# Another order of the opening and of the attention prologue in a two-layer adaLN transformer kernel

### What does this kernel compute?

```python
x = L0_attn_x                                       # (1, 1024, 256)
mod = (silu(L0_c) @ L0_wmod).reshape(1, 6, 1, 256)  # six modulation rows
sa, ca, ga, sb, cb, gb = (mod[:, i] for i in range(6))
h = layernorm(x) * (1 + ca) + sa                    # eps 1e-5
# attention, 16 heads of 128, causal
q = rope(h @ wq)                                    # (1, 1024, 16, 128)
c_kv = h @ w_down                                   # latent, (1024, 128)
k, v = split(c_kv @ w_up); k = rope(k)
out = softmax(mask(q @ k.T * 128 ** -0.5)) @ v
x = x + ga * (out @ wo)                             # ga, gb pass a floor of 0.25 first
h = layernorm(x) * (1 + cb) + sb
x = x + gb * moe(h)
...                                                 # a second layer of the same kind
```

### Which lines change?

In the opening: VectorE takes the statistics of the first four rows ahead of the modulation columns; ScalarE runs a square root on `eps` once ahead of them; of each four rows ScalarE norms two and GpSimd two, with scale 1/std and bias -mean/std; the low part of the columns is one subtraction by VectorE; the modulation row product 0 (shift and scale of the first norm, used as columns only) is left out, and product 1 runs ahead of the turns; the modulation weights come in three loads; the copies and the turns of the latent stand in another order. In the prologue: GpSimd does two rope sums and then two low parts; ScalarE's copies have another order. The semaphore `norm_sems.h` is no longer raised by the opening, and its later counts are lowered by that. `finish_modulation` adds 1 to the second scale row alone; these small edits and the declarations of semaphores are left out below.

```diff
...
-        std, rstd, neg_mean, cols = sb("op_std", [P, NT]), sb("op_rstd", [P, NT]), sb("op_neg", [P, NT]), sb("op_cols", [P, 2, KD])
+        std, rstd, nmr, cols = sb("op_std", [P, NT]), sb("op_rstd", [P, NT]), sb("op_nmr", [P, NT]), sb("op_cols", [P, 2, KD])
+        table_set = sb("op_table_set", [P, 1])
+        w_loaded = [sem(f"w{n}_loaded") for n in range(3)]
...
                                  allow_slow_non_contiguous=True).then_inc(c_loaded, 16)
                 wmod_d = src["L0_wmod"].rearrange("(k p) n -> p k n", p=P)
                 x_d = src["L0_attn_x"].rearrange("o (n p) d -> p (o n) d", p=P)
-                sp.dma_start(wmod[:, :, 0:512], wmod_d[:, :, 0:512]).then_inc(w0_loaded, 16)
+                def weights(n):
+                    sp.dma_start(wmod[:, :, n * 512:(n + 1) * 512], wmod_d[:, :, n * 512:(n + 1) * 512]).then_inc(w_loaded[n], 16)
+                weights(0)
                 sp.dma_start(x_res[:, 0:4, :], x_d[:, 0:4, :]).then_inc(x_loaded[0], 16)
+                sp.dma_start(eps_col[:], src["eps"]).then_inc(const_loaded, 16)
                 sp.dma_start(ident[:], src["ident"]).then_inc(const_loaded, 16)
-                sp.dma_start(eps_col[:], src["eps"]).then_inc(const_loaded, 16)
+                weights(1)
                 sp.dma_start(x_res[:, 4:8, :], x_d[:, 4:8, :]).then_inc(x_loaded[1], 16)
                 sp.dma_start(w_down[:], src["w_down_p"]).then_inc(down_loaded, 16)
+                weights(2)
                 sp.dma_start(tok.w_qk[:, 0:KD, :], src["wq_split"].rearrange("(k p) n -> p k n", p=P)[:, :, 0:DH]).then_inc(tok.w_ready, 16)
                 sp.dma_start(tok.w_qk[:, KD, :], src["w_k"][:, 0:DH]).then_inc(tok.w_ready, 16)
-                sp.dma_start(wmod[:, :, 512:6 * D], wmod_d[:, :, 512:6 * D]).then_inc(w1_loaded, 16)
                 for dst, name, loaded in late:
                     sp.dma_start(dst, src[name]).then_inc(loaded, 16)
             @block.scalar
             def _(act):
-                act.wait_ge(c_loaded, 32)
-                act.activation(s_col[:], c_col[:], ACT.Silu).then_inc(silu_done, 1)
-                act.wait_ge(const_loaded, 32)
-                for b in range(2):
+                def deviation(b):
                     act.wait_ge(norm_sems.mv, 4 * b + 4)
                     act.activation(std[:, 4 * b:4 * b + 4], mv[:, 4 * b:4 * b + 4, 1], ACT.Sqrt, bias=eps_col[:]).then_inc(std_done, 1)
-                act.wait_ge(down_loaded, 16)
-                act.activation(down_hi[:], w_down[:], ACT.Copy).then_inc(down_hi_done, 1)
-                act.wait_ge(cols_done, 2)
-                for b in range(2):
+                def rows_normed(b):
+                    act.wait_ge(nmr_done, b + 1)
+                    for t in (4 * b, 4 * b + 1):
+                        act.activation(h[:, t, :], x_res[:, t, :], ACT.Identity, scale=rstd[:, t:t + 1], bias=nmr[:, t:t + 1]).then_inc(h_act_done, 1)
+                def fold(b):
                     act.wait_ge(turned, 4 * b + 4)
                     act.activation(tok_T[:, 0, half(b)], turn_ps[0][b][:], ACT.Identity, scale=cols[:, 0, 0:1], bias=cols[:, 1, 0:1]).then_inc(fold0, 1)
+                def high(b):
                     act.wait_ge(fold0, b + 1)
                     act.wait_ge(fold1, b + 1)
                     act.activation(tok.hT_hi[:, :, half(b)], tok_T[:, :, half(b)], ACT.Copy).then_inc(hi_done, 1)
-                    if b == 0:
-                        act.wait_ge(tok.w_ready, 32)
-                        act.activation(tok.w_hi[0][:], tok.w_qk[:], ACT.Copy).then_inc(tok.w_hi_done, 1)
-                        act.wait_ge(mod_ready, 1)
-                        act.activation(modv[0][:, 0:512], mod_ps[:], ACT.Copy).then_inc(mod_copied, 1)
-                for b in range(2):
+                def latent_parts(b):
                     act.wait_ge(lat_copied, b + 1)
                     act.activation(tok.ckvT_hi[:, half(b)], ckvT[:, half(b)], ACT.Copy).then_inc(lat_hi_done, 1)
                     act.wait_ge(ckv_turned, b + 1)
                     act.activation(ckv[:, 4 * b:4 * b + 4, :], turn_ps[0][b][:].rearrange("p (n l) -> p n l", n=4), ACT.Copy).then_inc(ckv_copied, 1)
-                for n in (1, 2):
-                    act.wait_ge(mod_ready, n + 1)
-                    act.activation(modv[0][:, n * 512:(n + 1) * 512], (col_ps if n == 1 else mod_ps)[:], ACT.Copy).then_inc(mod_copied, 1)
+                def rows_copied(n):
+                    act.wait_ge(mod_ready, n)
+                    act.activation(modv[0][:, n * 512:(n + 1) * 512], (mod_ps if n == 1 else col_ps)[:], ACT.Copy).then_inc(mod_copied, 1)
+                act.wait_ge(c_loaded, 32)
+                act.activation(s_col[:], c_col[:], ACT.Silu).then_inc(silu_done, 1)
+                act.wait_ge(const_loaded, 32)
+                act.activation(table_set[:], eps_col[:], ACT.Sqrt)
+                deviation(0)
+                rows_normed(0)
+                deviation(1)
+                rows_normed(1)
+                act.wait_ge(cols_done, 2)
+                fold(0)
+                act.wait_ge(down_loaded, 16)
+                act.activation(down_hi[:], w_down[:], ACT.Copy).then_inc(down_hi_done, 1)
+                high(0)
+                fold(1)
+                high(1)
+                act.wait_ge(tok.w_ready, 32)
+                act.activation(tok.w_hi[0][:], tok.w_qk[:], ACT.Copy).then_inc(tok.w_hi_done, 1)
+                rows_copied(1)
+                latent_parts(0)
+                rows_copied(2)
+                latent_parts(1)
             @block.tensor
             def _(pe):
                 def rows(n):
+                    pe.wait_ge(w_loaded[n], 16)
                     for k in range(KD):
-                        mm = pe.matmul((col_ps if n == 1 else mod_ps)[:], s_wide[:, k, :], wmod[:, k, n * 512:(n + 1) * 512],
+                        mm = pe.matmul((mod_ps if n == 1 else col_ps)[:], s_wide[:, k, :], wmod[:, k, n * 512:(n + 1) * 512],
                                        start=(k == 0), stop=(k == KD - 1))
                     mm.then_inc(mod_ready, 1)
+                def turn(b):
+                    for t in range(4 * b, 4 * b + 4):
+                        if t % 4 < 2:
+                            pe.wait_ge(h_act_done, 2 * b + t % 4 + 1)
+                        else:
+                            pe.wait_ge(h_pool_done, 2 * b + t % 4 - 1)
+                        for k in range(KD):
+                            mm = pe.transpose(turn_ps[k][b][:, t % 4 * P:(t % 4 + 1) * P], h[:, t, k * P:(k + 1) * P], ident[:])
+                        mm.then_inc(turned, 1)
                 def latent(b):
-                    pe.wait_ge(lo0_done, b + 1)
-                    pe.wait_ge(lo1_done, b + 1)
+                    pe.wait_ge(lo_done, b + 1)
                     for k in range(KD):
                         for n, (w, x) in enumerate(((down_hi, tok.hT_hi), (down_lo, tok.hT_hi), (down_hi, tok.hT_lo))):
                             mm = pe.matmul(lat_ps[b][:], w[:, k, :], x[:, k, half(b)], start=(k == 0 and n == 0), stop=(k == KD - 1 and n == 2))
...
                     mm.then_inc(ckv_turned, 1)
                 pe.wait_ge(silu_done, 1)
-                pe.wait_ge(w0_loaded, 16)
+                pe.wait_ge(w_loaded[0], 16)
                 for j in range(2):
                     for i in range(KD):
                         for k in range(KD):
...
                                            start=(k == 0), stop=(k == KD - 1))
                 mm.then_inc(cols_ready, 1)
                 pe.wait_ge(wide_done, KD)
-                rows(0)
+                rows(1)
                 pe.wait_ge(const_loaded, 32)
-                for t in range(NT):
-                    pe.wait_ge(norm_sems.h, t + 1)
-                    for k in range(KD):
-                        mm = pe.transpose(turn_ps[k][t // 4][:, t % 4 * P:(t % 4 + 1) * P], h[:, t, k * P:(k + 1) * P], ident[:])
-                    mm.then_inc(turned, 1)
+                turn(0)
+                turn(1)
                 pe.wait_ge(down_lo_done, 1)
                 latent(0)
+                pe.wait_ge(cols_done, 2)
+                rows(2)
+                latent(1)
                 turn_latent(0)
-                pe.wait_ge(w1_loaded, 16)
-                pe.wait_ge(cols_done, 2)
-                rows(1)
-                latent(1)
                 turn_latent(1)
-                pe.wait_ge(mod_copied, 1)
-                rows(2)
             @block.vector
             def _(dve):
+                def factors(b):
+                    four = slice(4 * b, 4 * b + 4)
+                    dve.wait_ge(std_done, b + 1)
+                    dve.reciprocal(rstd[:, four], std[:, four]).then_inc(rstd_done, 1)
+                    dve.wait_ge(rstd_done, b + 1)
+                    dve.scalar_tensor_tensor(nmr[:, four], mv[:, four, 0], -1.0, rstd[:, four], ALU.mult, ALU.mult).then_inc(nmr_done, 1)
+                def folded(b):
```

(90 more changed lines are left out.)

### Where does the old version spend its time?

The page is one execution under the profiler, slowest core; times in us unless marked ns, Lnnn a source line. Parts: engine busy times, 40 slices in busy tenths (PEclk is TensorE's granted clock), DMA queues, the critical chain, the costliest instruction groups (busy, mean ns, idle before and its releaser), DMA issues. The chain is left out here.

```text
span 877.7 us, 15625 instructions
## 1 busy us (share of the span) xinstructions
PE 775.1 (88%) x5218; PEld 662.1 (75%) x5232; DVE 550.7 (63%) x1288; ACT 376.7 (43%) x804; POOL 377.5 (43%) x379
## 2 busy tenths in 40 slices
PE   5869999999999999999799749993697976999996
PEld 3549999898998899999799525762286855888885
DVE  3447777777777777776576567757545843545444
ACT  3256666665666566666632212221533232222221
POOL 3257777777777777775100021202201302534431
PEclk8889999999999999999999758997597985999998
DMA  8000000000000000000200707962002001121101
GB/s 326 26 18 10 2 9 9 9 9 9 9 9 9 9 9 9 1 1 2 79 19 25 246 25 238 285 199 71 23 1 66 1 1 37 43 63 42 50 19 48
DMA packets 23433, 45.32 MB, mean 52 GB/s; under 512 B 4192, under 2 KB 15840, under 8 KB 22752
## 3 DMA queue, kind: packets, MB, share of 16 engines
q1 hardware_dynamic: 22624, 42.68, 15.3%
q0 software_dynamic: 768, 2.10, 0.9%
HBM read 42.67 MB, written 2.10 MB: 51 GB/s over the span
## 5 line engine op out<-in xcount | busy, mean ns | idle before, releaser
L567 PE MATMUL o_ps<-wv_t,ckv 128*128 128x128 f32 x1152 | 152.3, 277 | 4.8 <-DVE outT L623 4.8
L567 PEld LDWEIGHTS o_ps<-wv_t,ckv 128*128 128x128 f32 x1152 | 138.5, 192 | 11.1 <-issue 10.5
L705 POOL TENSOR_SCALAR wide<-wide,rinv 128x128 f32<-128x128 f32 (+7 forms) x128 | 96.1, 751 | 104.3 <-DVE rinv L608 104.3
L668 ACT ACTIVATE wide<-s_ps,nmax 128x128 f32<-128x128 f32 (+7 forms) x128 | 95.0, 742 | 50.9 <-DVE nmax L615 50.3
L615 DVE CUSTOM_DVE_ANT_0 s_ps<-s_ps,mask_w 128x128 f32<-128x128 f32 (+7 forms) x128 | 96.9, 757 | 18.3 <-PE s_ps L544 15.5
L686 POOL TENSOR_TENSOR ckvT<-tok_T 128x512 f32<-128x512 f32 x64 | 82.7, 1292 | 15.1 <-DVE tok_T L596 15.1
L696 POOL TENSOR_TENSOR qk_lo<-ckvT,qk_hi 128x512 fp32r<-128x512 f32 x64 | 82.0, 1281 | 9.1 <-ACT qk_hi L634 9.1
L557 PE MATMUL t_ps<-ident,wide 128*128 128x128 f32 x576 | 83.9, 273 | 1.7 <-POOL wide L705 1.5
L655 ACT ACTIVATE wv_t<-t_ps 128x512 f32<-128x512 f32 (+3 forms) x128 | 66.0, 515 | 40.1 <-PE t_ps L557 39.0
L557 PEld LDWEIGHTS t_ps<-ident,wide 128*128 128x128 f32 x576 | 69.1, 140 | 12.3 <-POOL wide L705 2.9
L544 PE MATMUL s_ps<-qk_hi 128*128 128x256 f32 (+2 forms) x192 | 76.4, 398 | 1.9 <-ACT wo L677 1.9
(11 more groups left out here) (329 smaller groups left out, 1875.6 us busy)
## 6 DMA issues: line engine op xcount, KB each, us to landing
e_up<-in_w_up SPq DMA_DIRECT2D x16, 768.0 KB, 5.2
e_dn<-in_w_dn SPq DMA_DIRECT2D x16, 384.0 KB, 6.2
wu<-in_w_up SPq DMA_DIRECT2D x14, 320.0 KB, 3.1
w_qk<-in_wq_split SPq DMA_DIRECT2D x16, 128.0 KB, 2.2
wo<-in_wo_p SPq DMA_DIRECT2D x1, 2048.0 KB, 13.8
wd<-in_w_dn SPq DMA_DIRECT2D x14, 128.0 KB, 2.1
wide<-in_wmod_p SPq DMA_DIRECT2D x1, 1536.0 KB, 6.4
expand<-in_expand_t SPq DMA_DIRECT2D x1, 1216.0 KB, 7.4
```

Source lines behind the costliest of these rows:

```text
L567: mm = pe.matmul(o_ps[:, 0:P], ckv[:, kb, :], probsT[tv % 2][:, kb, :], start=(kb == 0), stop=(kb == tv))
L668: act.activation(out, view, ACT.Exp, bias=nmax[:, i % 4:i % 4 + 1], scale=-1.0, accum_out=rowsum[:, i % 4:i % 4 + 1]).then_inc(exp_done, 1)
L705: pool.tensor_scalar(p, p, rinv[:, t1 % 4:t1 % 4 + 1], 1.0, ALU.mult, ALU.mult).then_inc(norm_done, 1)
```

### What were the times without the change?

| | us |
|---|---|
| median of 3 runs | 877.47 (876.45 to 880.36) |
| the profiled execution, its own time | 879.65 |
| span of its trace | 877.7 |
| PE busy | 775.1 (88%) |
| DVE busy | 550.7 (63%) |
| ACT busy | 376.7 (43%) |
| POOL busy | 377.5 (43%) |

### What was expected?

Latency chains were taken to bound the opening, and an ACT and POOL chain the attention prologue, ahead of a PE-bound loop. Saving 5 us in each gave 877.5 - 5 - 5 = 867.5 us, range 864.5 to 871.

### What happened to the run time?

The edit saved 1.6% of the run time.

| | before | after |
|---|---|---|
| median of 4 runs, us | 878.91 (876.45 to 880.47) | 864.34 (862.96 to 866.18) |
| span of the profiled execution | 877.7 | 861.2 |
| PE busy | 775.1 | 765.8 |

The ratio is 0.9836, 95% interval 0.9812 to 0.986: 14.6 us faster, where 10 were forecast.

What follows compares the result with a forecast made beforehand.

Steps and rivals of the forecast that it cites:

- The loop passes it on whole: Steady loop: time lost ahead of it reaches the end undiminished, since it keeps PE 44.69 of 45 us busy.
- The first latent moves from 21.60 to about 19: Opening: earlier statistics and table load, rows shared by ACT and POOL, and one DVE subtraction start the first latent matmul sooner.
- The opening ends at 29 to 31, 5 us saved: Opening: its end was forecast at 29 to 31 us instead of 35, counted as 5 us saved.
- a risk, 2 us to be given back: Opening: the clock, half in 20 to 25 us, staying low through the second latent would give back 2 us.
- One of three products goes, the latent turns go behind the second latent: Opening, on PE: one row product (1.88 to 3.60 us) is dropped and latent transposes move later; part of the 5 us.
- Prologue 4.5 + 0.5 us: Attention prologue: fewer POOL waits and earlier weight copies save 4.5 us; PE's projection, already done, adds about 0.5.
- the smaller term: Attention prologue: the about 0.5 us added to the 4.5 by PE's projection being already done.
- A slower end through a cold start of the loop: Loop start: new PE gaps leave 25 us more at the lower clock, costing about 12, giving 880; slower had chance 0.02.

### Why the prediction fell short of the gain

The measured gain is 14.6 us, where 10 were forecast: 5 from the opening and 5 from the attention prologue. Its cause is two shorter latency chains ahead of a loop that cannot absorb or return anything, helped by a higher clock of TensorE in the opening. In the two profiles the opening ends 8.70 us earlier, and from there the steady loop, marked by its first group of eight value matmuls, is reached 5.46 us sooner. By time, the kernel with the changed opening and the old prologue took 0.9918 of the kernel before, 870.84 us against 877.50, and with both changes 0.9836, so each of the two is worth about 7 us. "Lower" and "higher pace" stand for the two levels of the clock, at which equal matmuls of 512 columns start 0.43 and 0.23 us apart.

- **The loop passes it on whole** was right: from the first steady groups on, the loop is the same with 44.70 of 45 us busy, against 44.69. With the changed opening alone the loop was reached 6.8 us earlier and the time fell by 6.7. The profiled execution was shorter by 16.5 us, 2.3 more than the 14.16 ahead of the loop. Nothing of the change acts behind that point, and in eight profiles of kernels that do the same work from there on the rest took 805.18 to 808.21 us, so the 2.3 lie within that scatter.
- **The first latent moves from 21.60 to about 19** was right: 18.76. The table load ran at 3.62, in idle time, statistics began at 8.19, the last rows were ready at 15.50 (forecast near 15). With statistics, table load and rows put back as before, the first latent came at 21.37 and the kernel took 868.56 us, 4.2 more, 5.9 by the ratios. The Trainium skill, page "ScalarE: Activation LUTs", section "What ACT_TABLE_LOAD costs", measures about 1283 ns for such a load; the traces agree with 1.28 us. The page adds about 1380 ns of drain, which these traces don't show: in the kernel before the load ended at 13.68 and the square root began at 13.70.
- **The opening ends at 29 to 31, 5 us saved** is the step that failed, by size: the opening ended at 26.60, 8.70 us earlier. The forecast had the first latent right and put 10 to 12 us from there to the end, without a sum for them. At the lower pace that is what the changed order takes: with modulation product 1 left out, which left the first latent where it was (18.80), the latent and the product behind it ran at the lower pace, as in the kernel before, and the opening ended 10.64 us later, at 29.44. In the changed kernel's profile they ran at the higher pace, and the same stretch took 7.84 us. So of the 8.70 us, 5.86 are latency and order, near the forecast, and 2.84 are the clock. First to second latent shows it closest: 7.22 us before, 5.33 and 5.36 in two runs with the new order at the lower pace, 3.04 at the higher, where the second latent no longer waits for TensorE but for VectorE's low part, done at 21.75. The forecast named the clock only as a risk, 2 us to be given back; the side on which it is high was not priced, and the range's low end of 864.5 lay just above the median of 864.34.
- **A part of the clock's gain went back**, in a place that the forecast didn't look at: in the changed kernel the lower pace fell on the first projections, from 27.6 to 30.6 us. From the first projection to the steady loop it took 28.88 us, and 28.20 to 28.21 in three runs with the same prologue whose projections ran at the higher pace. Against the profile without product 1, the changed kernel's is 2.84 us ahead at the end of the opening and 2.16 at the loop.
- **The clock isn't fixed by the code.** In four profiles of this same opening the first projection came at 26.60, 28.06, 28.59 and 26.34, always ahead of the range forecast: 6.7 to 9.0 us saved, with about 2 us of that spread being the clock. Which pace the executions without a profile had is not shown, so the clock's share of the 14.6 us is known for the profile only, 2.16 us at the loop.
- **One of three products goes, the latent turns go behind the second latent**: with TensorE's old order and the third product put back, the kernel took 868.00 us, 3.7 more, 5.1 by the ratios, and its opening ended 3.7 us later. About 1.2 of it is the first latent at the lower clock in that profile (six matmuls at 0.43 instead of 0.23), so an estimate for order and product is 2.5 us.
- **Prologue 4.5 + 0.5 us** was close, put a little low: 4.32 us to the exponential and 1.14 more until the loop is steady, and 6.14 in all against the runs whose projections ran at the higher pace, as before (34.34 to 28.20). The mechanism to the exponential was as forecast. Both orders are needed: from first projection to the mark in the loop 34.34 us before, 33.65 with GpSimd's new order alone (870.15 us), 31.61 with ScalarE's alone (867.82 us), 28.88 with both (864.34 us); the last three had the projections at the lower pace. Each alone leaves the other engine's wait in the alternation of sum, high part and low part. The forecast put the smaller term down to a projection that TensorE has already done by then. The clock has a hand in it: before, TensorE had waited 3.05 and 1.86 us for the folded weight copies and then ran the first scores and that projection at the lower pace. From the exponential to the loop it took 14.17 to 14.61 us in the three profiles in which the scores ran at the lower pace, and 13.00 to 13.03 in the five in which they ran at the higher. No run separates the two.
- **A slower end through a cold start of the loop** did not come: the clock was 1.00 from 50.84 to 95.84 us.

What sets the clock in the opening stays open. With modulation product 1 left out, TensorE stayed at the lower pace up to about 24 us and the kernel took 866.43 us with less work; that fits the idea that the product, by closing TensorE's gap ahead of the turns, helps the clock. But with the same product in place the first latent ran at the lower pace in one profile of four, and with product 0 in its place it did too. The Trainium skill, page "TensorE: Matmul & The Clock Gate", section "What's actually happening", says that activity releases the throttle and calls the number of matmuls at the lower clock "run-variable"; the four profiles of one opening agree, with 26.34 to 28.59.

### What carries over to other kernels?

Ahead of a saturated loop the work is a chain, and each microsecond taken out of it is a microsecond of the kernel: sum it engine by engine in queue order, and look for a wait in which an in-order engine holds work that another one needs. Where two engines hand pieces back and forth, try both queues together: in the profiles GpSimd's new order alone gave 0.7 us, ScalarE's alone 2.7, and both 5.5. Forecast TensorE's part of such a chain at both clock levels and let the range hold both; here the same code ended its opening anywhere from 26.34 to 28.59 us. Then follow the clock past the stretch: what it gave in the opening was in part taken back in the projections behind it.

### What did the runs show of the hardware?

- The granted clock of the record and the pace of the matmuls can differ at the start of a kernel. With modulation product 1 left out, the record says 1.00 from 15 to 25 us while matmuls of 512 columns follow each other at 0.43 us from 18.80 on, the interval that goes with 0.50 in 20 to 25 us of the kernel before. The pace of equal matmuls is the surer reading.
- GpSimd slows beside a large VectorE subtraction: the low part of 128x256 took 0.72 us alone in the changed kernel and, with the rows of before put back, 1.70 us where VectorE's 1024-column subtraction ran from 19.45 to 20.73; the one of 128x384 took 1.65 us beside such a subtraction in the changed kernel and 1.01 us in the kernel before, at 21.46, where VectorE was idle for most of it.
- Before, the table load for the square root began at 12.40, behind the statistics that its activation waits for. With a small square root on `eps` put ahead, the load began at 3.62, and that activation then waited for its data until 8.61, behind the load: a table load can run ahead of what its activation waits for.
